# Layer 1 of a CIN tower regrouped to 4 features by 32 hidden rows, with whole fp32 products

## The chip, the cores and the metric

One Trainium2 chip, eight cores (two dies of four). Each core runs the same program on 256 of the 2048 samples. The metric is the device time of the slowest core in microseconds; lower is better.

## The reference, cut to what matters

For every sample, 39 embedding rows of 16 numbers are gathered from 39 tables. Two layers of pairwise products follow, then a small dense tower:

```python
def _cin_layer(h, h0, W, b):
    z = jnp.einsum('bhd,bmd->bhmd', h, h0)
    z = z.reshape(z.shape[0], -1, z.shape[-1])
    y = jnp.einsum('oc,bcd->bod', W, z) + b[None, :, None]
    return jax.nn.relu(y)
...
y0 = _cin_layer(h0, h0, W0, b0)                        # 39 x 39 pairs -> 128 rows
next_hidden, direct0 = (y0[:, :H1, :], y0[:, H1:, :])  # 64 and 64 rows
direct1 = _cin_layer(next_hidden, h0, W1, b1)          # 64 x 39 pairs -> 128 rows
result = jnp.sum(jnp.concatenate([direct0, direct1], axis=1), axis=-1)
...
h = jnp.concatenate([z, dense_ctx], axis=1)
h = jnp.maximum(h @ W_top1 + b_top1, 0.0)              # 208 -> 512
h = jnp.maximum(h @ W_top2 + b_top2, 0.0)              # 512 -> 256
y = h @ W_top3                                         # 256 -> 1
```

## The kernel before, in words

**Tiles.** The 256 samples of a core are cut into nine tiles of 16, 32 (seven times) and 16 samples. A column is a sample and one of its 16 numbers, so a full tile has 512 columns and the first and last have 256. Partitions carry features, pairs or output rows.

**Rows of a tile.** POOL gathers the embedding rows by indirect DMA (`gather`, L420): 80 in all, 10 for a full tile, three tiles ahead. SP writes them to a scratch in HBM (`store`), reads them back as features by columns (`fetch` into `xf`, or `turn` straight from SBUF for the first two tiles), and, for layer 1, spreads them over partitions (`load`, L379): 20 DMAs for a tile, two for each of ten jobs. Each copies two features to 64 partitions, so `xb[:, n]` holds four features of job n. A load of tile u waits for the product of the same job of tile u-1, as `xb` holds one tile.

**Layer 0 (q jobs).** The products of pairs come from squares: a matmul with a 0/1 matrix sums each pair's two features in PSUM (`broadcast`, L652), and ACT squares the sums into `z`. There are 7 chunks of 128 pairs, in jobs q0 to q2 of two chunks and q3 of one. `weigh` (L664) multiplies by the weights and accumulates in `y0p`. ACT then takes ReLU of it (`layer0_out`, L480), writing the 64 hidden rows twice, to both halves of `y2` in PSUM, which has one half for even and one for odd tiles.

**Layer 1 (p jobs).** DVE multiplies `xb` by `y2` (`product`, L563) into `z`, 128 rows by two chunks: a chunk is two features by 64 hidden rows, 20 chunks in ten jobs p0 to p9. `weigh` accumulates in `y1p`; `layer1_out` and `sum_direct1` finish the tile.

**Two ways to multiply in fp32.** A job is *whole* (one fp32 matmul for each chunk, L678) or *split*: ACT copies the fp32r rounding of `z` to `zh` (L540, L477), DVE or POOL computes the rest `zl = z - zh` (`split_low`, L337), and three fp32r matmuls for each chunk (L688, L690, L697) take the place of the fp32 one. The lists `WHOLE_...` and `POOL_...` say which job of which tile goes which way. Before, the first three tiles have 7 whole p jobs, later ones 4, 3 and 2, and the q jobs are split.

**Order.** Each engine walks the same list, written out by hand: in slot t the p jobs of tile t, the q jobs of tile t+1, and at `("x", 0)` the rounding of the features of tile t+2 (`x_high` on ACT, `x_low` on DVE, for the last tiles on POOL). PE issues the broadcast of a job five jobs ahead of its weighing (`LAG`), and `z` is a ring of 7 jobs (`NZ`). `split_low` on DVE follows two jobs behind the product. In the last slot the dense tower of the first 240 samples (`top`, three stages) stands between p jobs, and that of the last 16 follows.

**Start.** The weights of layer 0 are prepared, then the q jobs of tile 0 run alone (`HEAD`). Eight matmuls without use (`WARM`, L739) run ahead of them.

Of the kernel before, what the change touches and what calls it, by code (L numbers as in the profile page):

```python
# [6 lines left out]
F32 = mybir.dt.float32  # L7
# [43 lines left out]
NP1 = (F + 1) // 2  # L51
# [9 lines left out]
LAST_P = ("p", NP1 // 2 - 1)  # L61
NPJ = NP1 // 2


GATHER_AHEAD = 3
POOL_FROM = 3
POOL_FIRST = [("q", 2), ("p", 3), ("p", 5), ("p", 7)]
POOL_LOW = [("q", 0), ("p", 0), ("q", 2), ("p", 5), ("p", 7)]
# [13 lines left out]
NZ = 7  # L82
NX = 3
WARM = 8
WARM_AT = 4
TURNED = 2
W1_HALVES = (slice(0, NP1 // 2), slice(NP1 // 2, NP1))
TURN_AT = (4, 10)
STORE_AT = 7
TOP_LOAD_AT = 3  # L90
Y0_AT = ORDER.index(LAST_Q) + LAG + 1
Y1_AT = 3
# [25 lines left out]

def tile_of(t, job):

    u = t + {"q": 1, "p": 0, "x": 2}[job[0]]
    return u if 0 <= u < NT else None
# [5 lines left out]
ZI = {tj: i for i, tj in enumerate(ZJ)}  # L128

# [13 lines left out]
def whole(t, job):  # L143
    return job in (WHOLE_HEAD if t < 0 else by_slot(t, WHOLE_EARLY, WHOLE_FIRST, WHOLE_LATE, WHOLE_LAST))


def on_pool(t, job):
    return job in by_slot(t, [], POOL_FIRST, POOL_LOW, POOL_LAST) and not whole(t, job)

# [3 lines left out]


# [23 lines left out]
def features(c):  # L178

    n, k = divmod(c, 2)  # L180
    return (4 * n + k, 4 * n + 2 + k if 4 * n + 2 + k < F else 4 * n + k)


# [9 lines left out]
def selections():  # L193

    sel = np.zeros((KX, NQ * P), np.float32)
    for row, h, m in pair_rows():
        sel[h, row] = sel[m, row] = 1
    sel[LOW_AT:LOW_AT + F] = sel[0:F]
    return sel


def dlrm_cin_tower(nc, table, idx_d, qa_d, qb_d, w1_d, sel_d, pairs_d, b0_d, b1_d,
                   t1_d, bt1_d, t2_d, bt2_d, t3_d, dense_d, xtile, out):
    with ExitStack() as ctx:
# [6 lines left out]
        idx_raw = sb("idx_raw", [P, 2, GATHER_FROM[NT]], I32)  # L211
# [4 lines left out]
        sel = sb("sel", [KX, NQ * P], F32R)  # L216
        xb = sb("xb", [P, NPJ, 2, C], F32)
# [21 lines left out]
        with ExitStack() as scratch:  # L239
            selb = sb("selb", [KX, NQ * P], BF16, scratch)  # L240
# [3 lines left out]
            pairs = sb("pairs", [P, NQ, F], F32, scratch)  # L244
        z = sb("z", [P, NZ, 2, C], F32)
        zh = sb("zh", [P, NZ, 2, C], F32R)
        zl = sb("zl", [P, NZ, 2, C], F32R)

# [12 lines left out]
        s_load = [sem(f"s_load{j}") for j in range(NPJ)]  # L261
# [16 lines left out]
        s_pw = sem("s_pw")  # L278
# [8 lines left out]
        s_y2 = sem("s_y2")  # L287
        s_r0 = sem("s_r0")
# [31 lines left out]

        def top_out(stage, k):


            free = (y2[:, NT % 2, :], y0p[:, :])
            if stage == 1:
                return free[k // 2][:, k % 2 * HALF:k % 2 * HALF + EARLY]
            return free[0][:, k * HALF:k * HALF + EARLY] if stage == 2 else free[1][0:1, 0:EARLY]

        def split_low(engine, t, job, s_lo):

            engine.wait_ge(s_hi, N_HI[t, job])
# [15 lines left out]
        def _(sp):  # L347
# [31 lines left out]
            def load(u, n):  # L379

                if u >= 1:
                    sp.wait_ge(s_prod, N_PROD[u - 1, ("p", n)])
                for m in range(2):
                    two = rows(u).rearrange("(f k s) d -> f k (s d)", f=FPAD // 2, k=2)[2 * n + m:2 * n + m + 1, :, :]
                    sp.dma_start(xb[m * H0:(m + 1) * H0, n, :, 0:cols(u)], two.to_broadcast([H0, 2, cols(u)]))\
                      .then_inc(s_load[n], 16)
# [4 lines left out]
            for u in range(NT):  # L391
# [8 lines left out]
                sp.wait_ge(s_store[u % 2], 16 * (u // 2 + 1))  # L400
                for n in range(NPJ):
                    load(u, n)

                    if u == 0 and n < len(TURN_AT):
                        turn(1, range(TURN_AT[n], (TURN_AT + (NG[1],))[n + 1]))
                    if u == 0 and n == STORE_AT:
                        store(1)
                    if u + 2 < NT and n == STORE_AT:
                        store(u + 2)
                if u + 2 < NT:  # L410
                    sp.wait_ge(s_store[u % 2], 16 * (u // 2 + 2))
                    fetch(u + 2)
# [6 lines left out]
        def _(pool):  # L419
# [15 lines left out]
            for t in range(NT):  # L435
                for n, job in enumerate(order(t)):
                    if job[0] == "p" and t + GATHER_AHEAD < NT and job[1] < NG[t + GATHER_AHEAD]:

                        pool.wait_ge(s_prod, N_PROD[t, job])
                        gather(t + GATHER_AHEAD, job[1])  # L440
# [16 lines left out]
        def _(act):  # L457
# [10 lines left out]

            def squares(t, job):
# [6 lines left out]
                if not whole(t, job):  # L476
                    last = act.activation(zh[at], added, ACT.Square)  # L477
                last.then_inc(s_hi, 1)

            def layer0_out(u):  # L480

                act.wait_ge(s_main, N_MAIN[u - 1, LAST_Q])
                if u >= 2:
                    act.wait_ge(s_prod, N_PROD[u - 2, LAST_P])
                if u >= 1:
                    act.wait_ge(s_red0, u)
                c = slice(0, cols(u))
                act.activation(y2[0:H0, u % 2, c], y0p[0:H0, c], ACT.Relu, bias=bias0[0:H0, :])
                act.activation(y2[H0:P, u % 2, c], y0p[0:H0, c], ACT.Relu, bias=bias0[0:H0, :]).then_inc(s_y2, 1)
                act.activation(r0[H0:P, c], y0p[H0:P, c], ACT.Relu, bias=bias0[H0:P, :]).then_inc(s_r0, 1)  # L490
# [41 lines left out]
            for t in range(NT):  # L532
                for n, job in enumerate(order(t)):
# [28 lines left out]
        def _(dve):  # L562
            def product(t, job):  # L563
                i = ZI[t, job]
                k = i % NZ
                dve.wait_ge(s_load[job[1]], 32 * (t + 1))
# [5 lines left out]
                dve.tensor_tensor(z[at], xb[:, job[1], :, c], y2[:, t % 2, c].unsqueeze(1).to_broadcast([P, 2, cols(t)]),  # L572
                                  ALU.mult).then_inc(s_prod, 1)
# [35 lines left out]
            dve.wait_ge(s_pl, 2)  # L609
            dve.tensor_copy(ph[H0:P, NP1 - 1, :], pl[H0:P, NP1 - 1, :].bitcast(F32)).then_inc(s_pl, 1)  # L610
            dve.tensor_copy(pl[0:H0, NP1 - 1, :], ph[0:H0, NP1 - 1, :].bitcast(F32))
            dve.wait_ge(s_pl, 3)
            dve.tensor_scalar(pl[H0:P, NP1 - 1, :], w1s[H0:P, NP1 - 1, :], 0.0, None, ALU.mult).then_inc(s_pw, 1)
            for t in range(NT):
                for n, job in enumerate(order(t)):
# [15 lines left out]
                    if n == Y0_AT + 2 and t + 1 < NT:  # L631
# [19 lines left out]
        def _(pe):  # L651
            def broadcast(t, job):  # L652
# [6 lines left out]
                for j, c in enumerate(chunks(job)):  # L659
                    mm = pe.matmul(sums(t, job)[:, j, 0:cols(u)], sel[:, c * P:(c + 1) * P],  # L660
                                   xt[:, u % NX, 0:cols(u)], start=True, stop=True)
                mm.then_inc(s_bcast, 1)

# [175 lines left out]
```

## Time and profile before

| | |
|---|---|
| median of the runs | 269.33 us (268.13 to 270.86, 3 runs) |
| the profiled execution | 271.0 us |
| span of its slowest core (core 3), first to last instruction | 269.2 us |
| spans of the eight cores | 252.5 to 269.2 us |
| busy in the span, core 3 | PE 205.5 us, DVE 188.1, POOL 156.9, ACT 133.5 |
| moved by DMA | 47.77 MB, of which queue q1 (SP) 45.51 MB |
| chain of waits, share of the span | PE 28%, DMA 20%, POOL 15%, issue 15%, DVE 10% |

Busy shares are means over stages with different limits, so the stages are read one by one. The span is shorter than the execution's time by what lies around it. A matmul's own duration in a list overlaps the next; the spacing in the chain of waits is its price. One fp32 matmul of a chunk leaves two records, so a whole job of two chunks is a piece "x4".

### The profile page before, as it was taken

What the parts mean: (1) busy time and instruction counts of PE and PEld (TensorE: products, weight loads), DVE (VectorE), ACT (ScalarE), POOL (GpSimd) and SP (SyncE); (2) the same over time, 40 slices, a digit from 0 to 9 for tenths busy, and PEclk for the clock granted to TensorE, in tenths of its full rate; (3) what the DMA queues carried; (4) which work ended last, traced back from release to release, by engine and by line L of the source; (5) the groups of instructions that cost most, each with busy time, mean ns of one, the idle gap of its engine ahead of it and who ended that gap; (6) DMA issues with size and microseconds to landing.
All of it is one profiled execution on the core that took longest, in us unless ns stands there. A gap on an engine that the chain in (4) does not pass through costs nothing.

```text
span 269.2 us, 2493 instructions; the slowest of 8 cores (252.5 to 269.2 us)
## 1 busy us (share of the span) xinstructions
PE 205.5 (76%) x771; PEld 144.3 (54%) x771; DVE 188.1 (70%) x187; ACT 133.5 (50%) x178; POOL 156.9 (58%) x113
## 2 busy tenths in 40 slices
PE   0044307598995999799589971799869999997996
PEld 0033206477662665476266640577457867764986
DVE  2013004689996996899299975589987999996911
ACT  1101006677815660973085808446845777463812
POOL 3777720447764556348479987955985376364400
PEclk9996755799999999999959998599959999999999
DMA  5383446579689999999999599969999999992000
GB/s 128 75 217 54 91 99 155 163 181 222 128 178 218 228 226 239 251 245 241 237 242 240 87 221 225 229 124 209 228 233 244 223 237 236 235 216 89 0 2 0
DMA packets 34243, 47.77 MB, mean 177 GB/s; under 512 B 17453, under 2 KB 24268, under 8 KB 34230
## 3 DMA queue, kind: packets, MB, share of 16 engines
q1 hardware_dynamic: 31238, 45.51, 72.8%
q0 software_dynamic: 2560, 0.66, 3.2%
q10 hardware_dynamic: 432, 1.45, 1.7%
q8 instruction: 6, 0.10, 0.2%
q14 instruction: 7, 0.06, 0.1%
HBM read 46.82 MB, written 0.66 MB: 176 GB/s over the span
## 4 chain that ended last, share of the span: by engine, by line
PE 28%; DMA 20%; POOL 15%; issue 15%; DVE 10%; another core or an unknown queue 6%; ACT 5%; SPq 1%; ACTq 0%; DVEq 0%; POOLq 0%
DMA xf<-feature_rows 8%; POOL xg L422 7%; DVE z L572 7%; POOL zl L337 7%; DMA xg<-in_table,idx 6%; DMA feature_rows<-xg 6%; PE y1p L678 5%; PE y1p L697 4%; PE y1p L688 3%; PE y1p L690 3%; PE bb L660 3%; ACT zh L540 2%; PE y0p L678 2%; DVE zl L337 1%
## 5 line engine op out<-in xcount | busy, mean ns | idle before, releaser
L422 POOL DMA_INDIRECT xg<-in_table,idx x80 | 94.3, 1179 | 56.7 <-DVE z L572 39.7
L572 DVE TENSOR_TENSOR z<-xb,y 128x1024 f32<-128x1024 f32 (+1 forms) x90 | 96.5, 1097 | 8.3 <-PE y1p L697 5.0
L337 POOL TENSOR_TENSOR zl<-z,zh 128x1024 fp32r<-128x1024 f32 (+1 forms) x25 | 58.0, 2318 | 36.9 <-ACT zh L540 24.0
L337 DVE TENSOR_TENSOR zl<-z,zh 128x1024 fp32r<-128x1024 f32 (+1 forms) x48 | 67.2, 1401 | 9.2 <-ACT zh L540 5.9
L678 PE MATMUL y1p<-z,w1s 128*128 128x512 f32 (+1 forms) x164 | 69.7, 552 | 0.8 <-ACT r L496 0.8
L540 ACT ACTIVATE zh<-z 128x1024 fp32r<-128x1024 f32 (+1 forms) x49 | 46.4, 961 | 30.5 <-DVE z L572 29.8
L660 PE MATMUL bb<-xt,sel 103*128 103x512 f32 (+1 forms) x61 | 27.4, 529 | 37.1 <-ACT z L475 12.7
L678 PEld LDWEIGHTS y1p<-z,w1s 128*128 128x128 f32 x164 | 31.2, 193 | 21.2 <-issue 16.3
L688 PE MATMUL y1p<-zh,ph 128*128 128x512 f32 (+1 forms) x98 | 41.9, 433 | 0.0
L475 ACT ACTIVATE z<-bb 128x1024 f32<-128x1024 f32 (+2 forms) x35 | 29.5, 845 | 24.2 <-remote 15.9
L660 PEld LDWEIGHTS bb<-xt,sel 103*128 103x128 f32 x61 | 13.4, 235 | 48.1 <-issue 32.4
L690 PE MATMUL y1p<-zh,pl 128*128 128x512 f32 (+1 forms) x89 | 34.8, 396 | 0.0
L697 PE MATMUL y1p<-zl,ph 128*128 128x512 f32 (+1 forms) x89 | 28.4, 393 | 2.7 <-POOL zl L337 2.4
L477 ACT ACTIVATE zh<-bb 128x1024 fp32r<-128x1024 f32 (+2 forms) x33 | 28.6, 867 | 0.0
L688 PEld LDWEIGHTS y1p<-zh,ph 128*128 128x128 f32 x98 | 20.2, 206 | 7.1 <-issue 3.8
L467 ACT ACTIVATE xt<-xf 39x512 fp32r<-39x512 f32 (+1 forms) x9 | 5.2, 579 | 35.2 <-DMA xf<-feature_rows 35.2
L690 PEld LDWEIGHTS y1p<-zh,pl 128*128 128x128 f32 x89 | 18.5, 208 | 5.1 <-issue 1.7
L697 PEld LDWEIGHTS y1p<-zl,ph 128*128 128x128 f32 x89 | 16.6, 199 | 8.1 <-POOL zl L337 4.1
L688 PE MATMUL y0p<-zh,qh 128*128 128x512 f32 (+1 forms) x48 | 19.0, 400 | 0.0
L690 PE MATMUL y0p<-zh,ql 128*128 128x512 f32 (+1 forms) x48 | 18.2, 381 | 0.0
L334 DVE TENSOR_TENSOR zh<-z,zh 32x512 fp32r<-32x512 f32 (+1 forms) x9 | 6.4, 709 | 16.8 <-ACT zh L477 16.5
L732 PE MATMUL bb<-qt,pairs 128*39 128x128 f32 x14 | 3.0, 405 | 16.1 <-issue 16.1
(73 smaller groups left out, 157.8 us busy)
## 6 DMA issues: line engine op xcount, KB each, us to landing
xb<-feature_rows SPq DMA_DIRECT2D x140, 256.0 KB
xb<-feature_rows SPq DMA_DIRECT2D x40, 128.0 KB
xg<-in_table,idx POOLq DMA_INDIRECT x80
w1s<-in_w ACTq DMA_DIRECT2D x2, 640.0 KB
feature_rows<-xg SPq DMA_DIRECT2D x7, 80.0 KB, 3.4
t1s<-in_t SPq DMA_DIRECT2D x1, 512.0 KB
t2s<-in_t SPq DMA_DIRECT2D x1, 512.0 KB
xf<-feature_rows SPq DMA_DIRECT2D x6, 78.0 KB
```

What stands on the lines that cost most here:

```text
L334: engine.tensor_tensor(zh[at], z[at], zh[at].bitcast(F32), ALU.subtract).then_inc(s_lo, 1)
L337: engine.tensor_tensor(zl[at], z[at], zh[at].bitcast(F32), ALU.subtract).then_inc(s_lo, 1)
L422: pool.indirect_dma_start(xg[:, k, :], None, table, bass.IndirectOffsetOnAxis(idx[:, k:k + 1], 0))\
L475: last = act.activation(z[at], added, ACT.Square)
L477: last = act.activation(zh[at], added, ACT.Square)
L540: act.activation(zh[at], z[at], ACT.Copy).then_inc(s_hi, 1)
L572: dve.tensor_tensor(z[at], xb[:, job[1], :, c], y2[:, t % 2, c].unsqueeze(1).to_broadcast([P, 2, cols(t)]), ALU.mult).then_inc(s_prod, 1)
L660: mm = pe.matmul(sums(t, job)[:, j, 0:cols(u)], sel[:, c * P:(c + 1) * P], xt[:, u % NX, 0:cols(u)], start=True, stop=True)
L678: mm = pe.matmul(y[:, c0], (qw if job[0] == "q" else w1s)[:, c, :], z[:, k, j, c0], start=(c == 0), stop=False)
L688: pe.matmul(y[:, c0], wh[:, c, :], high, start=(c == 0), stop=False)
L690: pe.matmul(y[:, c0], wl[:, c, :], high, start=False, stop=False)
L697: mm = pe.matmul(y[:, c0], (wl if last else wh)[:, c, :], zl[:, k, j, c0], start=False, stop=last)
```

## The change

Layer 1 is cut another way. A chunk is now four features by 32 hidden rows: 10 feature groups (`NG1`) by two halves of the hidden rows (`NV`), again 20 chunks in ten jobs; p0 to p4 use the first half, p5 to p9 the second. The features then go to 32 partitions each in `xm`, which holds two tiles: four DMAs for a tile (eight for tile 0), that move 10 features to 32 partitions each. The hidden rows must stand four times over, which a matmul does: `layer0_out` writes them as fp32r to the lower half of `yhl`, DVE's new `y_low` puts the rest into its upper half, and PE's new `spread` adds both by a 0/1 matrix into `y2[:, v]`, which now holds the two halves of one tile.

All jobs but q3 are whole, in all tiles. Only q3 keeps its split. POOL is left with gathers and `x_low` of three tiles. `z` has 9 buffers, `zh` and `zl` have 6 (`NS`). The gathers of a tile stand at products 0, 0, 1, 1, 2 to 7. SP stores and fetches tile u ahead of loading tile u-1. The warming matmuls go, as do the copies that mended the last chunk of the old weights. The stages of the tower write their sums to other PSUM buffers, as the last slot no longer uses `bb` and needs `y2`.

```diff
-NP1 = (F + 1) // 2
+XG, HB = 4, 32
+NG1 = FPAD // XG
+NV = H0 // HB
+NP1 = NV * NG1
+LEFT = P - (FPAD - F) * HB
...
 GATHER_AHEAD = 3
-POOL_FROM = 3
...
+GATHERS_AT = (0, 0, 1, 1, 2, 3, 4, 5, 6, 7)
...
-WHOLE_EARLY = [("p", 0), ("p", 1), ("p", 2), ("p", 4), ("p", 5), ("p", 6), ("p", 8)]
-WHOLE_FIRST = [("p", 0), ("p", 2), ("p", 4), ("p", 8)]
-WHOLE_LATE = [("p", 2), ("p", 4), ("p", 8)]
-WHOLE_LAST = [("p", 0), ("p", 2)]
+WHOLE_EARLY = [job for job in ORDER if job != LAST_Q]
+WHOLE = WHOLE_LATE = WHOLE_EARLY
+WHOLE_LAST = WHOLE_EARLY
...
-NZ = 7
+NZ = 9
+NS = 6
-WARM = 8
...
-STORE_AT = 7
+TURN_AT = (4,)
+Y_LOW_AT = 13
+Y_SPREAD_AT = (0, 3)
-Y1_AT = 3
+Y1_AT = 5
...
+def load_parts(u):
+    return ((0, 2), (2, NG1)) if u == 0 else ((0, NG1),)
+
+def parts(job):
+    return [(c, k0, slice(0, LEFT if job[0] == "p" and c % NG1 == NG1 - 1 else P)) for k0, c in enumerate(chunks(job))]
...
-    sel = np.zeros((KX, NQ * P), np.float32)
+    sel = np.zeros((P, (NQ + NV) * P), np.float32)
...
+    for v in range(NV):
+        for row in range(P):
+            h = v * HB + row % HB
+            sel[h, (NQ + v) * P + row] = sel[H0 + h, (NQ + v) * P + row] = 1
...
-        xb = sb("xb", [P, NPJ, 2, C], F32)
+        xm = sb("xm", [P, 2, NG1, C], F32)
+        yhl = sb("yhl", [P, C], F32R)
...
-            def load(u, n):
-                if u >= 1:
-                    sp.wait_ge(s_prod, N_PROD[u - 1, ("p", n)])
-                for m in range(2):
...
+            def load(u):
+                if u >= 2:
+                    sp.wait_ge(s_prod, N_PROD[u - 2, LAST_P])
+                for part, (g0, g1) in enumerate(load_parts(u)):
+                    for m in range(XG):
+                        one = rows(u).rearrange("(g m s) d -> m g (s d)", g=NG1, m=XG)[m:m + 1, g0:g1, :]
+                        sp.dma_start(xm[m * HB:(m + 1) * HB, u % 2, g0:g1, 0:cols(u)],
+                                     one.to_broadcast([HB, g1 - g0, cols(u)])).then_inc(s_load[u][part], 16)
             turn(0, range(NG[0]))
             store(0)
             turn(1, range(TURN_AT[0]))
-            for u in range(NT):
+            sp.wait_ge(s_store[0], 16)
+            load(0)
+            turn(1, range(TURN_AT[0], NG[1]))
+            store(1)
+            sp.wait_ge(s_store[1], 16)
+            for u in range(2, NT):
+                store(u)
+                sp.wait_ge(s_store[u % 2], 16 * (u // 2 + 1))
+                fetch(u)
+                load(u - 1)
...
+            load(NT - 1)
...
             def layer0_out(u):
                 act.wait_ge(s_main, N_MAIN[u - 1, LAST_Q])
-                if u >= 2:
-                    act.wait_ge(s_prod, N_PROD[u - 2, LAST_P])
                 if u >= 1:
+                    act.wait_ge(s_y2, NV * u)
+                    act.wait_ge(s_ylo, u)
                     act.wait_ge(s_red0, u)
...
+                act.activation(yhl[hidden, c], y0p[hidden, c], ACT.Relu, bias=bias0[hidden, :])
+                act.activation(r0[:, c], y0p[:, c], ACT.Relu, bias=bias0[:, :]).then_inc(s_r0, 1)
...
             def product(t, job):
...
-                if job == ("p", 0):
-                    dve.wait_ge(s_y2, t + 1)
+                if j == 0:
+                    dve.wait_ge(s_y2, NV * t + v + 1)
...
+                dve.tensor_tensor(z[at], xm[:, t % 2, 2 * j:2 * j + 2, c],
+                                  y2[:, v, c].unsqueeze(1).to_broadcast([P, 2, cols(t)]), ALU.mult).then_inc(s_prod, 1)
+
+            def y_low(u):
+                dve.wait_ge(s_r0, u + 1)
+                c = slice(0, cols(u))
+                dve.tensor_tensor(yhl[direct, c], r0[hidden, c], yhl[hidden, c].bitcast(F32), ALU.subtract)\
+                   .then_inc(s_ylo, 1)
...
+            def spread(u, v):
+                pe.wait_ge(s_ylo, u + 1)
+                if u >= 1:
+                    pe.wait_ge(s_prod, N_PROD[u - 1, ("p", (v + 1) * NJV - 1)])
+                pe.matmul(y2[:, v, 0:cols(u)], sel[:, (NQ + v) * P:(NQ + v + 1) * P], yhl[:, 0:cols(u)],
+                          start=True, stop=True).then_inc(s_y2, 1)
...
-            for _ in range(WARM):
-                pe.matmul(bb[:, NB - 1, 0, :], sel[:, 0:P], sel[:, 0:C], start=True, stop=True)
...
             for tj in HEAD:
                 weigh(*tj)
+            spread(0, 0)
+            spread(0, 1)
...
+                    for v in range(NV):
+                        if t >= 1 and i - FIRST_JOB[t] == Y_SPREAD_AT[v]:
+                            spread(t, v)
...
-    w1 = a["L0_rec_W1"].reshape(L0, H, F).transpose(2, 1, 0)
...
+    w1 = a["L0_rec_W1"].reshape(L0, NV, HB, F)
+    w1 = np.concatenate([w1, np.zeros((L0, NV, HB, FPAD - F), w1.dtype)], axis=3)
+    w1 = w1.reshape(L0, NV, HB, NG1, XG).transpose(4, 2, 1, 3, 0).reshape(P, NP1, L0)
```

## Rows read from the trace of the kernel before

**Rows 1.** Spans of cores (us, mean granted clock), and the other die's median

```profile
core 0: 268.5 us, clock 0.903
die 1 (median of its cores): 254.7 us, clock 0.939
```

**Rows 2.** The page's 40 slices of the span, tenths, core 3

```profile
PEclk9996755799999999999959998599959999999999
DMA  5383446579689999999999599969999999992000
```

**Rows 3.** Stages of core 3: us, busy of each engine, clock, DMA share, GB/s

```profile
131.00:160.00 29.00, 23.00 (x73) 15.20 (x73) 24.73 (x20) 15.79 (x19) 22.38 (x14) 0.88 0.90 200
160.00:187.00 27.00, 19.05 (x60) 13.09 (x61) 17.71 (x14) 15.88 (x19) 18.93 (x13) 0.81 0.90 196
187.00:214.00 27.00, 23.76 (x81) 16.80 (x80) 24.09 (x18) 17.26 (x21) 19.25 (x10) 0.87 1.01 231
```

**Rows 4.** Waits of core 3 from 131 to 203 us: total us, times, longest

```profile
ACT xt L467 <- DMA xf<-feature_rows: 20.2, 3, 9.7
```

**Rows 5.** The page's DMA issues: form, count, size

```profile
xb<-feature_rows SPq DMA_DIRECT2D x140, 256.0 KB
```

**Rows 6.** Chain of waits, core 3, 87 to 108 us: start, us, what

```profile
87.40 8.73 DMA xg<-in_table,idx
96.15 7.25 DMA feature_rows<-xg
103.42 4.46 DMA xf<-feature_rows
```

**Rows 7.** Chain of waits of core 3, from 205 to 212 us

```profile
205.41 1.72 PE y1p L678 x4
207.12 0.47 PE bb L660 x2
...
210.40 0.24 PE y0p L688
...
211.81 0.23 PE y1p L688
```

**Rows 8.** Groups of instructions, core 3: count, busy us, mean ns, idle before

```profile
L572 DVE TENSOR_TENSOR z<-xb,y 128x1024 f32<-128x1024 f32 x70 | 83.4, 1215 | 8.1 <-PE y1p L697 5.0 <-issue 1.7 <-PE y0p L697 0.4
L343 DVE TENSOR_TENSOR xt<-xf,xt 39x512 fp32r<-39x512 f32 x5 | 3.4, 685 | 11.0 <-ACT xt L467 11.0
```

**Rows 9.** Chain of waits of core 0, its first 70 us

```profile
24.12 18.48 another core or an unknown queue
...
49.02 0.18 PE y0p L684
...
52.12 0.94 PE bb L660 x2
...
57.10 0.86 PE y1p L678 x4
...
62.40 0.24 PE y0p L684
```

**Rows 10.** Chain of waits of core 3, the last slot

```profile
247.16 0.70 ACT r L496
...
250.59 0.41 PE y L711 x2
...
255.97 3.24 PE y L718 x16
...
261.36 0.90 PE y0p L724 x4
...
262.81 0.25 PE y1p L697 x2
```

**Rows 11.** What reads the biases, core 4: ns min/median/max, first and last start

```profile
L488 ACT ACTIVATE y<-y0p,bias x9: 435/648/649, 28.3 to 225.6; 64x512 f32<-64x512 f32 x7, 64x256 f32<-64x256 f32 x2
```

**Rows 12.** All cores from 207 to 250 us, columns as in rows 3: core 0

```profile
207.00:250.00 43.00, 41.65 (x172) 29.71 (x172) 40.31 (x42) 26.88 (x38) 21.82 (x11) 1.00 0.84 198
```

More of the change, by code:

```diff
@@ L128 @@
 ZI = {tj: i for i, tj in enumerate(ZJ)}
+FIRST_JOB = [min(i for i, tj in enumerate(ZJ) if tj[0] == t) for t in range(NT)]
 def count_upto(chosen):
@@ L143, in whole @@
 def whole(t, job):
-    return job in (WHOLE_HEAD if t < 0 else by_slot(t, WHOLE_EARLY, WHOLE_FIRST, WHOLE_LATE, WHOLE_LAST))
+    return job in (WHOLE_HEAD if t < 0 else by_slot(t, WHOLE_EARLY, WHOLE, WHOLE_LATE, WHOLE_LAST))
 def on_pool(t, job):
-    return job in by_slot(t, [], POOL_FIRST, POOL_LOW, POOL_LAST) and not whole(t, job)
+    return job in by_slot(t, [], POOL_LOW, POOL_LATE, POOL_LAST) and not whole(t, job)
 def has_low(t, job):
     return not whole(t, job) and not on_pool(t, job)
+SPLIT = [tj for tj in ZJ if not whole(*tj)]
+SI = {tj: i for i, tj in enumerate(SPLIT)}
 N_MAIN = count_upto(lambda t, j: True)
@@ L260, in dlrm_cin_tower @@
         s_xf = [sem(f"s_xf{k}") for k in range(2)]
-        s_load = [sem(f"s_load{j}") for j in range(NPJ)]
+        s_load = [[sem(f"s_load{u}_{k}") for k in range(len(load_parts(u)))] for u in range(NT)]
         s_sel = sem("s_sel")
@@ L399, in _ @@
                     sp.dma_start(bt2s[:, :], bt2_d).then_inc(s_top, 16)
[L400 to L412, printed above, removed]
+            load(NT - 1)
             for part, columns in enumerate((slice(0, EARLY), slice(EARLY, B))):
@@ L436, in _ @@
                 for n, job in enumerate(order(t)):
-                    if job[0] == "p" and t + GATHER_AHEAD < NT and job[1] < NG[t + GATHER_AHEAD]:
+                    if job[0] == "p" and t + GATHER_AHEAD < NT and job[1] in GATHERS_AT:
                         pool.wait_ge(s_prod, N_PROD[t, job])
-                        gather(t + GATHER_AHEAD, job[1])
+                        for g in range(NG[t + GATHER_AHEAD]):
+                            if GATHERS_AT[g] == job[1]:
+                                gather(t + GATHER_AHEAD, g)
                     if n == X_LOW_AT and X_POOL <= t + 2 < NT:
@@ L476, in squares @@
                 if not whole(t, job):
-                    last = act.activation(zh[at], added, ACT.Square)
+                    high_free(t, job)
+                    last = act.activation(zh[split_used((t, job))], added, ACT.Square)
                 last.then_inc(s_hi, 1)
@@ L626, in _ @@
                         x_low(dve, t + 2)
+                    if n == Y_LOW_AT and t + 1 < NT:
+                        y_low(t + 1)
                     if n == Y1_AT + 2 and t >= 1:
@@ L659, in broadcast @@
                 for j, c in enumerate(chunks(job)):
[L660 removed]
+                    mm = pe.matmul(sums(t, job)[:, j, 0:cols(u)], sel[0:KX, c * P:(c + 1) * P],
                                    xt[:, u % NX, 0:cols(u)], start=True, stop=True)
                 mm.then_inc(s_bcast, 1)
+            def spread(u, v):
[4 more added lines that the diff above has]
+                          start=True, stop=True).then_inc(s_y2, 1)
             def weigh(t, job):
@@ L666, in weigh @@
                 k, c0 = i % NZ, slice(0, cols(u))
+                if not whole(t, job):
+                    ks = SI[t, job] % NS
                 y, wh, wl = (y0p, qh, ql) if job[0] == "q" else (y1p, ph, pl)
@@ L676, in weigh @@
                         pe.wait_ge(s_prod, N_PROD[t, job])
-                    for j, c in enumerate(chunks(job)):
-                        mm = pe.matmul(y[:, c0], (qw if job[0] == "q" else w1s)[:, c, :], z[:, k, j, c0], start=(c == 0), stop=False)
+                    for c, k0, r in parts(job):
+                        mm = pe.matmul(y[:, c0], (qw if job[0] == "q" else w1s)[r, c, :], z[r, k, k0, c0],
+                                       start=(c == 0), stop=(job[0] == "p" and c == NP1 - 1))
                     mm.then_inc(s_main, 1)
@@ L694, in weigh @@
                     pe.wait_ge(s_lo_v, N_LO_V[t, job])
-                for j, c in enumerate(chunks(job)):
-                    last = job[0] == "p" and c == NP1 - 1
-                    mm = pe.matmul(y[:, c0], (wl if last else wh)[:, c, :], zl[:, k, j, c0],
-                                   start=False, stop=last)
+                for c, k0, r in parts(job):
+                    mm = pe.matmul(y[:, c0], wh[r, c, :], zl[r, ks, k0, c0],
+                                   start=False, stop=(job[0] == "p" and c == NP1 - 1))
                 mm.then_inc(s_main, 1)
```

95 lines of the change are left out of this document (44 added, 51 removed).

## The prediction

> **What bounds the kernel now.** First the spans by core. Core 0 ends at 268.5 us, its die's others within 3 us of it, and the median of the other die is 254.7 [rows 1]. So the slowest core is one of die 0, and its stages are the ones to read. Second the slices of the span [rows 2]: DMA is full from about 75 us to 235 but for one slice, and the granted clock falls three times after 130 us. Third the stages of core 3 [rows 3]: from 131 to 214 us PE is busy 66 of 83 us, at a mean clock of 0.81 to 0.88, and no other engine is full. Fourth who waits there [rows 4]: ACT sits 20.2 us for the features of a coming tile (`xf`). They come late because the copies for layer 1 fill the queue: 20 of 256 KB for a tile [rows 5] are 5.24 MB, or 23 us at the 231 GB/s of [rows 3]; behind them, one chain of gather, store and fetch took 8.7 + 7.3 + 4.5 = 20.4 us [rows 6]. So the middle of the run is bound by transfers, and PE pays with idle time and with the lower of its two clock levels. The first and last third are PE's.
>
> **Prices on PE** at the full clock. A whole job of 512 columns is a piece of 1.72 us, an fp32r matmul 0.235 (two in 0.47), and a split job 1.41 (from 210.40 to 211.81) [rows 7]. So every job that becomes whole costs PE 0.31 us more. That is the price of the change on PE, and I take PE to become the bound everywhere.
>
> **What is freed.** ACT loses its roundings, DVE and POOL their `split_low`. DVE then has in a slot ten products of 1.215 us [rows 8] and five smaller ones (`x_low`, the rest of q3, `y_low`, two sums) of about 0.7 by the nearest row, 0.685 [rows 8]: 15.6 us. POOL has ten gathers. Both are below PE's slot (24.7, below), so none of it lies on the path.
>
> **Transfers.** Bytes for layer 1 halve: 2.62 MB, 11.4 us a tile at 231 GB/s. No row shows 32 partitions as a target. At half that rate it is 23 us, still under a slot of 24.7, so neither end enters the sum; the range's upper part takes the second. Is the cover enough? The last gather of tile t+3 follows product p7 of slot t. With 9 buffers that product can run when four jobs of the slot are weighed, about 8 us in. Issue and the old loaded chain of 20.4 us [rows 6] bring the features at 30 us, 5 us into slot t+1; the first broadcast that needs them is issued five jobs ahead of slot t+2, 16 us into slot t+1. The margin is 11 us. The load of tile t+2 stands behind that fetch on SP's queue, lands some 12 us later, 17 us into slot t+1, and PE weighs from it 3 us into slot t+2: margin 11 us, or none at half the rate. The six weight transfers of the tower follow one such load and use about 5 of these.
>
> **New on the path.** `y_low` and `spread` replace the second copy of `y2`. Within a slot q3 is weighed after six jobs, 10.9 us in; two ACT operations and `y_low` (0.7 each by [rows 8]) end at 13.2; PE reaches `spread` five jobs ahead of the next slot, at 16. Margin 3 us. Each `spread` costs PE an fp32r matmul, 0.235. The gathers put two on some products, which POOL does while PE weighs. DVE waiting for `y_low` holds back p9, which PE needs 8 us later. SP's six `turn` pieces of tile 1 now follow eight loads rather than two; the few us of six more issues lie under a wait of ACT of 18.5 us [rows 9], and without that cover would add to the start. Larger `sel` costs ACT 0.3 us by its columns, ahead of the same wait.
>
> **The sum,** for core 0, which starts last on the path. The start is left as it is: the weighing of the head ends at 49.2 us [rows 9]. Then:
> - first broadcast: 2.9 us later before [rows 9]; `y_low` (0.4 at 256 columns), a spread and its round trip (0.5) less one ACT operation (0.4): 3.4.
> - up to q3 of slot 0: seven broadcasts 1.65, p0 to p2 at 0.86 (256 columns, [rows 9]) 2.6, q0 to q2 5.2, q3 0.2, or 9.6. Before, the same stretch had 8.7 us of work (three split q jobs, 4.2, in place of 5.2) and took 62.6 - 52.1 = 10.5 [rows 9], as the clock was low at its head: 1.8 more. Together 11.4.
> - to q3 of slot 1: p3 to p9 of the half tile 6.0, three whole q and three whole p jobs 10.3, broadcasts and spreads 2.1, q3 0.2: 18.7.
> - five full slots: 10 p and 3 q jobs at 1.72 are 22.4, broadcasts 1.65, spreads 0.47, q3 0.24: 24.7 each, 123.5.
> - to q3 of the half tile 8: 7 + 3 p jobs 17.2, q half 2.6, the rest 1.4: 21.2.
> - the end: seven p jobs 12.0; the wait for ReLU of tile 7, as now, 0.8; ten half jobs 8.6 and a spread 0.2; three stages of the tower 3.2 + 3.2 + 0.9 [rows 10]; from the last weighing at 263.0 to the span's end at 269.2 [rows 10], 6.2. Together 35.2.
>
> 49.2 + 3.4 + 11.4 + 18.7 + 123.5 + 21.2 + 35.2 = 262.6 us, against a slowest span of 269.2: 6.6 less. The profiled execution took 271.0, 1.7 above the median of the runs, so the sum goes against the median: 269.3 - 6.6 = 262.7. I predict **263 us**. Die 1 starts 21 us earlier [rows 11] and gives all of that away only if it waited for loads for more than 20 us, so it doesn't set the time.
>
> **A rule that speaks against this.** From 207 to 250 us core 0's PE was busy 41.65 of 43 us and was granted 1.00 of its clock throughout, the upper of its two levels (1.2 and 2.4 GHz) [rows 12]; this is one of eight rows, and all eight show 1.00. The Trainium skill, TensorE: Matmul & The Clock Gate, Part 1 (the note on a peak-current limiter), says that a die on which three cores run dense matmuls is held to 13/16 of the clock; 213 us of PE's path would then become some 260 by that page's figure. The row speaks against it here: all cores dense for 43 us, and no fall.
>
> **Rivals.**
> 1. *The late start of die 0 shrinks.* ACT waits 18.5 us for something that the trace does not name, up to 42.7 us [rows 9]; on die 1 the same operation (the bias is its operand) runs at 28.3 us and not at 49 [rows 11]. If crowded transfers cause it, fewer loads in that time ease it. For: tile 0's loads halve. Against: the wait begins before any load is issued. A gain of 3 to 10 us on top, 253 to 260 us, where die 1 with its wait for tile 1's load is next. Chance 0.14.
> 2. *Part of the stall stays.* From 131 to 214 us PE is idle for 17 us now (83 less 66) [rows 3]. The features come through the same chain, and four large loads stand in front of the next store. If a third to half of the 17 us stays, with the fall of the clock that goes with it, 5 to 9 us come back: 267 to 272, no change. Chance 0.18.
> 3. *Slower: PE pays the higher price and the whole stall stays.* One mechanism, at one place: ACT's wait for `xf` [rows 4] is set by the gathers' issue and the latency of the chain, not by the loads. Then the 17 us stay on top of the sum: 280 us, and it is slower than now from 9.4 of them (272). For: the chain's three transfers are all still there, one behind the other. It decides from the point where the chain takes 31 us and not 20.4, as the margin is 11. Against: DMA was full while it took 20.4. Chance 0.10.
> 4. *The clock falls under the dense load.* PE's whole path of 213 us runs at a lower level for part of it; each 10 us at the level 0.5 cost 5, and 20 us of it make it slower than before. Against: [rows 12]. The rule above is this rival. Chance 0.03.
>
> **Numbers.** The forecast has 0.55; alone it would reach from 259 to 267 (the head's start of 46 to 49 us between cores, 1 us for the cold start either way, 3 us of small waits). With the rivals: below 252 or above 271 I leave 2 in 10. What a measurement can tell from no change is 1%, 2.7 us. Faster by that (below 266.6): nearly all of the forecast and rival 1, 0.68. Within it: 0.18. Slower: rivals 3 and 4 and a little of 2, 0.14.
>
> **What would show it.** Right: PE busy in nearly all of each slot from the first broadcast to the end, at clock 1.00, slots of 24.7 us, POOL and ACT half idle, DMA under 60% in the middle, no ACT wait for `xf`. Wrong: a stretch of idle PE before `broadcast` (features late) or with DVE waiting for `xm` (loads late); `spread` waiting for `y_low`; a whole job above 1.72 us at clock 1.00; first hidden rows of die 0 well off 49 us, in either direction.

## The result, and the profile after

The changed kernel takes 261.74 us (median of four runs, 260.95 to 263.75), the kernel before 269.56 beside it: a ratio of 0.967, 95% interval 0.957 to 0.977. A fifth execution on record took 258.81. The forecast was 263. In some executions of the later sets two neighbouring cores show a mean clock near 0.85 and the time is 284 to 288 us; the ratios leave those out, though medians of a set can hold them.

The spans of the cores; the two dies now end almost together (before: [rows 1]).

```profile
core 0: 259.6 us, clock 0.928
...
die 0 (median of its cores): 258.2 us, clock 0.938
die 1 (median of its cores): 255.4 us, clock 0.957
```

The page's slices (core 0, tenths; before: [rows 2]). PE is full from the eighth slice to the tower at the end, the granted clock is 1.00 from the twelfth, where a slice shows 9, and DMA is full in one or two slices at a time.

```profile
PE   0408002999999999999999999999999999998996
...
PEclk9977855698899999999999999999999999999996
DMA  6837504894599599559827964892569091000000
```

Two full slots of core 0, from one weighing of q3 to the next: us, busy of PE, PEld, DVE, ACT, POOL, granted clock, DMA share, GB/s (before: [rows 3]).

```profile
78.50:103.20 24.70, 24.70 (x63) 11.78 (x63) 15.18 (x15) 6.61 (x9) 9.54 (x10) 1.00 0.89 171
...
127.80:152.50 24.70, 24.70 (x64) 11.79 (x63) 14.41 (x14) 6.61 (x9) 10.71 (x11) 1.00 0.69 117
```

PE is busy in all of a slot, at its upper level, and a slot is the 24.7 us of the sum; DVE, ACT and POOL lie under it. That is as forecast. What was not: DMA's share is 0.69 to 0.89, not under 0.6. What SP moves is now dearer by the byte, as its queue q1 shows on the two pages (packets, MB, share of 16 engines), before and after:

```profile
q1 hardware_dynamic: 31238, 45.51, 72.8%
```

```profile
q1 hardware_dynamic: 26478, 24.64, 51.6%
```

72.8% of 269.2 us for 45.51 MB is 4.31 us per MB, 51.6% of 259.6 for 24.64 is 5.44. The bytes fall to 54%, the time of the engines to 68%.

The start of core 0 in its chain of waits (start us, us, what; before: [rows 9]):

```profile
24.49 16.47 another core or an unknown queue
...
40.98 0.47 ACT yhl L517
...
42.31 0.60 PE y L705
...
44.56 1.19 PE bb L696 x2
...
51.87 5.15 PE y0p L724 x12
57.02 0.23 PE y0p L731
```

The head is weighed at 25 us and not at 49, and the wait without a name stands behind it now. It ends near where it ended before, at 41 (then 42.7), so here it acted as a wait up to a time, not as a step to be added. Then the clock: right behind this start cores 0 and 1 run at 0.81, between TensorE's two levels of 1.2 and 2.4 GHz, while core 2, on the same die and as busy, is granted 1.00. Columns as above:

```profile
core 0: us, PE busy (x) PEld busy (x) DVE busy (x) ACT busy (x) POOL busy (x), PEclk, DMA share, GB/s
57.50:72.60 15.10, 15.10 (x48) 10.31 (x47) 10.65 (x12) 6.08 (x9) 7.64 (x8) 0.81 0.59 83
...
core 2: us, PE busy (x) PEld busy (x) DVE busy (x) ACT busy (x) POOL busy (x), PEclk, DMA share, GB/s
57.50:72.60 15.10, 15.10 (x55) 10.11 (x54) 11.59 (x13) 6.30 (x9) 7.26 (x9) 1.00 0.66 85
```

Die 1 has its first hidden rows 15 us earlier, weighs slot 0 at 46 us and not at 57, and gives nearly all of that away in slot 1 (28 to 29 us in place of 18.7). In the chain of core 4:

```profile
43.81 20.91 DMA xm<-feature_rows
64.72 0.02 issue
64.74 1.23 DVE z L603
```

The load of tile 1 is issued at 42.4, behind the store and fetch of tile 2, and lands 20.9 us after its last issue.

### The profile page after: what moved, and what is told of

It is laid out like the page before. It is cut to its first block, busy times and chain, and to the rows that moved or that the text cites. A ratio compares the mean times of both kernels' runs of the same rounds, so it can differ in the third digit from the quotient of the medians.

```text
span 259.6 us, 1895 instructions; the slowest of 8 cores (254.7 to 259.6 us)
## 1 busy us (share of the span) xinstructions
PE 221.8 (85%) x644; PEld 123.2 (47%) x644; DVE 129.6 (50%) x145; ACT 63.4 (24%) x96; POOL 82.6 (32%) x88
## 3 DMA queue, kind: packets, MB, share of 16 engines
q1 hardware_dynamic: 26478, 24.64, 51.6%
## 4 chain that ended last, share of the span: by engine, by line
PE 83%; another core or an unknown queue 6%; issue 3%; DMA 3%; ACT 3%; DVE 1%; SPq 0%; ACTq 0%; DVEq 0%
PE y1p L724 54%; PE y0p L724 15%; PE bb L696 6%; DMA qb<-in_qb 3%; PE y L705 2%; PE y0p L762 1%; PE bb L776 1%; PE y L819 1%; ACT ph L540 1%; ACT z L503 1%; PE y0p L731 1%; PE bb L756 1%; PE bb L755 1%; ACT r L524 0%
## 5 line engine op out<-in xcount | busy, mean ns | idle before, releaser
L724 PE MATMUL y1p<-z,w1s 128*128 128x512 f32 (+3 forms) x360 | 150.3, 556 | 0.8 <-ACT r L524 0.8
L603 DVE TENSOR_TENSOR z<-xm,y 128x1024 f32<-128x1024 f32 (+1 forms) x90 | 95.2, 1099 | 29.2 <-PE y1p L724 16.6
L443 POOL DMA_INDIRECT xg<-in_table,idx x80 | 78.7, 984 | 80.4 <-DVE z L603 61.5
L724 PEld LDWEIGHTS y1p<-z,w1s 128*128 128x128 f32 (+1 forms) x360 | 69.9, 196 | 61.4 <-issue 53.0
L503 ACT ACTIVATE z<-bb 128x1024 f32<-128x1024 f32 (+2 forms) x35 | 29.2, 842 | 75.0 <-PE bb L696 74.9
L724 PE MATMUL y0p<-z,qw 128*128 128x512 f32 (+1 forms) x108 | 46.8, 564 | 0.0
L696 PE MATMUL bb<-xt,sel 103*128 103x512 f32 (+1 forms) x61 | 29.3, 559 | 7.3 <-issue 5.9
L724 PEld LDWEIGHTS y0p<-z,qw 128*128 128x128 f32 x108 | 21.4, 200 | 20.2 <-issue 18.8
L705 PE MATMUL y<-yhl,sel 128*128 128x512 f32 (+1 forms) x18 | 13.1, 737 | 17.3 <-DVE yhl L610 17.3
L517 ACT ACTIVATE yhl<-y0p,bias 64x512 fp32r<-64x512 f32 (+1 forms) x9 | 5.7, 635 | 70.9 <-PE y0p L731 50.6
L524 ACT ACTIVATE r<-y1p,bias 128x512 f32<-128x512 f32 (+1 forms) x9 | 5.8, 640 | 16.8 <-PE y1p L724 16.7
L731 PE MATMUL y0p<-zh,qh 128*128 128x512 f32 (+1 forms) x9 | 6.7, 747 | 0.0
```

What stands on the lines that cost most here:

```text
L443: pool.indirect_dma_start(xg[:, k, :], None, table, bass.IndirectOffsetOnAxis(idx[:, k:k + 1], 0))\
L503: last = act.activation(z[at], added, ACT.Square)
L517: act.activation(yhl[hidden, c], y0p[hidden, c], ACT.Relu, bias=bias0[hidden, :])
L524: act.activation(r1[:, 0:cols(u)], y1p[:, 0:cols(u)], ACT.Relu, bias=bias1[:, :]).then_inc(s_r1, 1)
L603: dve.tensor_tensor(z[at], xm[:, t % 2, 2 * j:2 * j + 2, c], y2[:, v, c].unsqueeze(1).to_broadcast([P, 2, cols(t)]), ALU.mult).then_inc(s_ ...
L696: mm = pe.matmul(sums(t, job)[:, j, 0:cols(u)], sel[0:KX, c * P:(c + 1) * P], xt[:, u % NX, 0:cols(u)], start=True, stop=True)
```

## The experiments

Theory A took the prediction's reading: the transfers made the stall in the middle, the halved copies ended it, and whole products are a price on PE. Its rival B: the gain came from the engines that whole products free.

**Five jobs split again**

```diff
-WHOLE = WHOLE_LATE = WHOLE_EARLY
-WHOLE_LAST = WHOLE_EARLY
+SPLIT_P = [("p", n) for n in (1, 3, 5, 7, 9)]
+WHOLE = [job for job in WHOLE_EARLY if job not in SPLIT_P]
+WHOLE_LATE = WHOLE_LAST = WHOLE
...
+POOL_LOW = POOL_LATE = POOL_LAST = [("p", 3), ("p", 7)]
```

> The changed kernel with p1, p3, p5, p7 and p9 split again from slot 1 on (lows of p3 and p7 on POOL, of the others on DVE). Theory A (PE is the bound, the change gained by its transfers, and whole products are now a cost of 0.31 us each): full slots of 23.1 us in place of 24.7, in all 11 to 12 us less, about 250 us. Rival B (the gain came from freeing ACT, DVE and POOL of roundings and rests): PE waits for the split chain, slots stay at 24.7 or grow, 262 us or more.

Measured 254.91 us (250.47 to 258.17), ratio 0.941 (0.933 to 0.949). A full slot of core 0, columns as above:

```profile
96.70:119.70 23.00, 23.00 (x73) 13.56 (x73) 19.44 (x19) 11.34 (x14) 15.95 (x13) 1.00 0.72 138
```

Three such slots have a mean of 23.07 us, four of the changed kernel 24.68: 1.6 us less for five jobs, 0.32 each. So the price of a whole job stands, and PE is the bound in the full slots of the changed kernel. This part of A held, and B's forecast of slots no shorter than 24.7 fell.

**The kernel before, with whole products only**

```diff
-WHOLE_EARLY = [("p", 0), ("p", 1), ("p", 2), ("p", 4), ("p", 5), ("p", 6), ("p", 8)]
...
+WHOLE_EARLY = [job for job in ORDER if job not in (("q", NQ // 2), ("p", NP1 // 2 - 1))]
+WHOLE_FIRST = WHOLE_EARLY
+WHOLE_LATE = WHOLE_EARLY
+WHOLE_LAST = WHOLE_EARLY
```

> The kernel before, with its copies to 64 partitions and its order of transfers, and with every job whole except q3 and p9. Theory A: the transfers of 5.24 MB a tile still bind the middle, ACT still waits about 20 us for xf, and PE pays the price of whole jobs in the first and last third: 268 to 276 us. Rival B: most of the gain shows without the new copies: 260 to 264 us.

Measured 263.07 us (261.28 to 267.05), against 271.31 for the kernel before in the same set: 0.970 by the medians, without an interval, but each of its six executions is below each of the seven beside it (267.74 to 273.98). A's forecast of 268 to 276 fell. Two slots of core 3, columns as above:

```profile
105.80:129.40 23.60, 23.60 (x62) 11.54 (x62) 15.99 (x15) 8.40 (x11) 9.72 (x11) 1.00 1.05 246
157.30:180.90 23.60, 23.60 (x62) 11.55 (x62) 15.38 (x15) 7.87 (x11) 9.81 (x9) 1.00 1.03 231
```

DMA is full with the old copies, and PE is full as well. The waits of core 3 from 78 to 235 us say why (engine, tile, what it waits for: total us, times, longest). First the kernel before, then this one:

```profile
ACT xt L467 <- DMA xf<-feature_rows: 35.2, 5, 9.7
...
PE bb L660 <- POOL xt L343: 11.2, 2, 8.0
...
PE bb L660 <- DVE xt L343: 9.3, 3, 4.2
```

```profile
ACT xt L467 <- DMA xf<-feature_rows: 49.5, 6, 12.0
PE bb L660 <- DVE xt L343: 2.3, 1, 2.3
```

ACT waits *longer* for the features (49.5 us against 35.2), and PE waits 2.3 us for `xt`, which is made of them, against 20.5. So the length of ACT's wait in [rows 4] is no price: much of it is the wait of an engine with nothing else to do. What PE paid for has two sources, as the chain of core 3 in the kernel before shows (start us, us, what):

```profile
111.98 8.34 DMA xg<-in_table,idx
120.34 8.81 DMA feature_rows<-xg
129.16 4.89 DMA xf<-feature_rows
...
163.32 2.35 POOL zl L337
165.81 1.77 POOL xg L422
...
167.86 0.94 POOL xg L422
168.86 1.27 POOL xt L343
170.26 1.19 PE bb L660 x2
```

In slot 4 (29.3 us from weighing to weighing) the features land at 134 us, PE waits for them, and that slot is still 27.9 us here. In slot 5 (33.5 us) `x_low` on POOL stands behind rests and gathers, and that slot falls to 23.6. Over half of PE's 20.5 us, 11.2, is of the second kind.

**The kernel before, with POOL's rests only taken away**

```diff
 def whole(t, job):
-    return job in (WHOLE_HEAD if t < 0 else by_slot(t, WHOLE_EARLY, WHOLE_FIRST, WHOLE_LATE, WHOLE_LAST))
+    pooled = by_slot(t, [], POOL_FIRST, POOL_LOW, POOL_LAST) if t >= 0 else []
+    return job in pooled or job in (WHOLE_HEAD if t < 0 else by_slot(t, WHOLE_EARLY, WHOLE_FIRST, WHOLE_LATE, WHOLE_LAST))
 def on_pool(t, job):
-    return job in by_slot(t, [], POOL_FIRST, POOL_LOW, POOL_LAST) and not whole(t, job)
+    return False
```

> The kernel before, with only those jobs made whole whose rests POOL computed (four or five in each slot from slot 3 on); DVE keeps its own, and the copies to 64 partitions stay. Theory C (POOL's rests hold back the gathers behind them, so that features come late): the long slots of 29 and 32 us vanish, slots are 22.4 to 23.5 us, 256 to 263 us in all. Rival D (the old transfers, or the rests on DVE and the roundings on ACT, make the stall): slots of 28 us and more stay, 266 to 273 us.

Measured 260.01 us (256.54 to 263.34), ratio 0.955 (0.939 to 0.972): with four or five more jobs whole in a slot and the old copies it is no worse than the changed kernel's 0.967. The edit also ends ACT's roundings of these jobs; the run with five splits has five such roundings in a slot and no full slot above 25.5 us, so they alone don't make the stall. C holds for the sum and for slot 5. It doesn't for every slot: on core 3 they are 23.8, 24.3, 30.1, 22.4 and 25.2 us from slot 2 on. In the long one, slot 4, PE waits 5.2 us for features that land at 134 us, with DMA at 1.02 from 112 to 135 us, so D has this slot:

```profile
PE bb L661 <- DVE xt L344: 7.1, 2, 5.2
```

**The new copies alone**

```diff
-WHOLE_EARLY = [job for job in ORDER if job != LAST_Q]
-WHOLE = WHOLE_LATE = WHOLE_EARLY
-WHOLE_LAST = WHOLE_EARLY
+WHOLE_EARLY = [("p", 0), ("p", 1), ("p", 2), ("p", 4), ("p", 5), ("p", 6), ("p", 8)]
+WHOLE = [("p", 0), ("p", 2), ("p", 4), ("p", 8)]
+WHOLE_LATE = [("p", 2), ("p", 4), ("p", 8)]
+WHOLE_LAST = [("p", 0), ("p", 2)]
...
-POOL_FROM = 1
+POOL_FROM = 3
+POOL_LOW = [("q", 2), ("p", 3), ("p", 5), ("p", 7)]
+POOL_LATE = [("q", 0), ("p", 0), ("q", 2), ("p", 5), ("p", 7)]
```

> The changed kernel with the lists of before: the same jobs split in the same slots, the same rests on POOL from slot 3 on. So the new copies, two buffers and the spread stand alone, without whole products. Theory C (POOL's four or five rests of 2.3 us hold back its gathers, so features come late, whatever the copies move): slots of 26 to 30 us in slots 4 to 6, 260 to 268 us in all. Rival G (the halved bytes end the stall by themselves): slots of 22 to 24 us, 248 to 257 us.

Measured 273.80 us (271.58 to 274.60), ratio 1.016 (0.997 to 1.036). In sum the new copies bring nothing by themselves, and G fell. Slots are 27 to 34 us in two places on every core, though not for C's reason: ACT no longer waits for `xf`. Waits of core 0, 78 to 235 us:

```profile
PE y L706 <- DVE yhl L611: 10.2, 4, 3.3
PE bb L697 <- POOL xt L367: 7.6, 1, 7.6
```

PE waits for the new `y_low`, which takes 2.71 us in two slots of every core and 0.69 in most others (why, the run with the start rebuilt shows), and still for `x_low` on POOL.

**Each load twice**

```diff
+                        sp.dma_start(xd[m * HB:(m + 1) * HB, g0:g1, 0:cols(u)],
+                                     one.to_broadcast([HB, g1 - g0, cols(u)])).then_inc(s_again, 16)
```

> The changed kernel with each load of xm issued a second time into a tile that nothing reads, so that 5.24 MB a tile move as before while order and double buffer are the new ones. Theory A1 (the bytes decide): transfers fill about 23 us of a slot of 24.7 plus what stands behind them, features come late, slots grow to 26 to 30 us, 268 to 280 us in all. Theory A2 (the two buffers and the fetch ahead of the load decide, the bytes are hidden): slots stay at 24.7 once started, 260 to 265 us.

Measured 357.82 us (347.17 to 360.16), far above A1's range. Slots are 31 to 42 us, and in the chain of core 4 each transfer is slow, one behind the other on SP's queue:

```profile
211.84 17.01 DMA xg<-in_table,idx
228.87 15.59 DMA feature_rows<-xg
...
253.72 22.61 DMA xm<-feature_rows
```

The queue moves 45.61 MB in 71.2% of 356.0 us, or 5.56 us per MB, so 5.24 MB take some 29 us by this estimate and don't fit under a slot of 24.7; in the old form, at 4.31, they take 22.6. The halving is needed for the new layout. The edit also lets a load wait for the second copies of the one before, and leaves `zh` and `zl` two buffers; core 4's list of waits on SP's queue has none for those copies.

**Two edits of the start.** First the load of tile 1 ahead of the store and fetch of tile 2:

```diff
             sp.wait_ge(s_store[1], 16)
+            load(1)
             for u in range(2, NT):
...
-                load(u - 1)
+                if u > 2:
+                    load(u - 1)
```

> The changed kernel with the load of tile 1 issued ahead of the store and fetch of tile 2. Theory: on die 1 slot 1 (28 us) loses its wait for that load and comes near 18.7 us, so cores 4 to 7 end 8 to 10 us sooner, 245 to 248 us; die 0, which starts at 41 us by its own wait, ends as now, 256 to 260, and the time stays within 1%. Rival: the fetch of tile 2 behind that load comes late instead, and the wait only moves: cores 4 to 7 still end above 253 us.

Measured 264.85 us (263.96 to 268.56), ratio 0.977 (0.968 to 0.985); cores 4 to 7 end at 255.9 to 259.0. The rival was right. The chain of core 4, with the last gather of tile 2, its store and its fetch, now in the crowd of that load:

```profile
35.96 12.91 DMA xg<-in_table,idx
...
48.89 7.02 DMA feature_rows<-xg
...
55.93 1.99 DMA xf<-feature_rows
```

Then the gathers of tile 2 behind the first hidden rows, with the changed kernel itself beside it:

```diff
             for u in range(GATHER_AHEAD):
+                if u == 2:
+                    pool.wait_ge(s_r0, 1)
                 for g in range(NG[u]):
```

> The changed kernel with the ten gathers of tile 2, the last of those issued ahead of slot 0, put behind the first hidden rows (POOL waits for them). Theory E (the unnamed wait of die 0 lasts for as long as POOL issues gathers, 15 of them here, to 26 us): ReLU of tile 0 on cores 0 to 3 runs at 27 to 31 us and not at 41. Rival F (the wait ends at a set time): it runs at 40 to 42 as before, the gathers of tile 2 follow at 42 to 54, slot 1 waits for them, and die 0 ends some 10 us later, 265 to 272 us in all.

> The changed kernel as it is, to stand beside the others of this set: 260 to 264 us by every theory.

The changed kernel: 259.72 us at the lowest, ratio 0.966 (0.953 to 0.979). With the gathers late: 261.50 at the lowest, so no gain in time is shown, but F fell and ReLU comes when E said. Core 0, POOL and then ACT (start us, us, instruction, idle before and what ended it):

```profile
22.57 0.94 POOL L443 DMA_INDIRECT xg<-in_table,idx  x1 [0.30 <-issue]
29.03 1.60 POOL L443 DMA_INDIRECT xg<-in_table,idx  x1 [5.52 <-ACT r L520]
```

```profile
27.94 0.46 ACT L519 ACTIVATE yhl<-y0p,bias 64x256 fp32r<-64x256 f32 x1
```

ReLU of tile 0 runs at 27.9, 26.6, 27.1 and 31.3 us on cores 0 to 3, and not at 41. In the changed kernel POOL issues its last early gather at 36.1 and the ReLU follows at 41.0:

```profile
36.13 0.94 POOL L443 DMA_INDIRECT xg<-in_table,idx  x1 [0.30 <-issue]
```

In this run and the two below that also hold these gathers back, ReLU of tile 0 runs at 23 to 32 us on every core. So the early gathers bring the wait about. That it lasts exactly as long as they do is not shown: on core 0 of the changed kernel beside this run ReLU is at 33.4 us, with gathers issued up to 37.0. What in them holds it is not shown either. The 10 to 14 us gained are lost again in slot 1 (29.6 to 35.3 us on die 0), which now waits for the load of tile 1 as die 1 does.

**Seven jobs split**

```diff
+SPLIT_P = [("p", n) for n in (1, 3, 4, 6, 7, 8, 9)]
...
+POOL_LOW = POOL_LATE = POOL_LAST = [("p", 3), ("p", 6), ("p", 8)]
```

> The changed kernel with seven jobs of a slot split from slot 1 on (p1, p3, p4, p6 to p9; rests of p3, p6 and p8 on POOL). If PE is still the bound: full slots of 22.5 us, 4 to 6 us below the run with five splits (254.9). If DVE (ten products and four rests, 20.6 us of a slot) or the gathers behind POOL's three rests bind: slots stay at 23 us or become uneven, no gain on five splits.

Measured 270.97 us (265.70 to 272.91), worse than five. In the profiled execution cores 0 and 1 are at 0.81 from 56 to 220 us, so the time says little. But core 3, at 1.00 for nearly all of the run, has slots of 24.3 to 29.2 us too until its gathers end, and PE there waits for `y_low` on DVE:

```profile
PE y L704 <- DVE yhl L609: 8.4, 5, 1.8
```

**The start rebuilt, on five splits**

```diff
-    return ORDER_FIRST if t == 0 else ORDER
+    return ORDER_FIRST if t <= 1 else ORDER
```

with the two edits of the start above.

> The changed kernel with five split jobs a slot as in the run with five splits (254.9), the gathers of tile 2 behind the first hidden rows, the load of tile 1 ahead of the store and fetch of tile 2, and p0 to p2 at the head of slot 1 as they are of slot 0. If the start is bound by the gathers on die 0 and by the load of tile 1 behind store and fetch on both: q3 of slot 0 at 44 to 47 us on all cores, q3 of slot 1 at 63 to 68 (74 to 77 now), slots of 23.1 after that, 243 to 249 us. If the features of tile 2 are late instead: slot 1 ends at 73 or later and nothing is gained on five splits, 252 us or more.

Measured 258.14 us (256.88 to 259.56), ratio 0.961 (0.945 to 0.977): slot 0 is weighed at 45 to 47 us on seven cores as expected, slot 1 only at 78 to 82. The features of tile 2 land at 55 to 59 us, and `x_low` of tile 2 stands in slot 0 on DVE, ahead of the products that slot 0 still lacks. Three slots are 24.5 us and not 23.1, and the reason is a row of core 3 beside a row of POOL:

```profile
106.73 2.83 DVE L613 TENSOR_TENSOR yhl<-r,yhl 64x512 fp32r<-64x512 f32 x1 [1.37 <-ACT r L521]
```

```profile
106.65 2.35 POOL L359 TENSOR_TENSOR zl<-z,zh 128x1024 fp32r<-128x1024 f32 x1
```

`y_low` takes 0.69 us where no rest of POOL runs beside it. Here it ends 0.56 us after POOL's rest, as if it had begun when that was done. Products, with one operand in PSUM, keep their 1.22 us beside POOL's rests. The Trainium skill, SBUF — State Buffer, section Who interferes with whom, says that a DVE instruction with two SBUF inputs contends with a GpSimd instruction that reads SBUF, and describes the port pair that they share as an exclusive lock. The trace agrees (2.83 against 0.69 us). The same lengthening stands in the runs above: with seven splits `y_low` takes 2.0 to 2.9 us in four slots on cores 2 to 7, with the copies alone 2.71 in two.

**Five splits, all rests on DVE**

```diff
+POOL_LOW = POOL_LATE = POOL_LAST = []
```

> The changed kernel with p1, p3, p5, p7 and p9 split from slot 1 on, as in the run with five splits, but all five rests on DVE and none on POOL. Theory H (a tensor_tensor of DVE between two SBUF tiles waits while POOL runs a rest, so y_low took 2.8 us beside the rest of p7): y_low is 0.69 us in every slot, slots are 23.1 us on all cores, 248 to 254 us. Rival: DVE, with 21.8 us of work in a slot of 23.1, comes late by itself: PE waits for y_low or the rests, slots of 24 us and more, 255 us or above.

Measured 254.13 us (252.09 to 255.58), ratio 0.937 (0.929 to 0.944). `y_low` is 0.69 us in every full slot, so H is right about the lock. From slot 2 on full slots are 23.0 to 25.0 us but for one of 31.6 on core 1, where a product waits 8.0 us for the load of its tile, which lands 23.4 us after 67.8; against the rests on POOL (0.941) the time isn't different.

**And the features of tile 2 straight from SBUF**

```diff
-TURNED = 2
+TURNED = 3
...
+            load(1)
+            sp.wait_ge(s_xt, 1)
+            turn(2, range(NG[2]))
```

> The kernel of the run before this one (five rests on DVE), and a new start: the gathers of tile 2 behind the first hidden rows, p0 to p2 at the head of slot 1, the load of tile 1 next, and the features of tile 2 turned straight from SBUF, piece by piece, instead of by way of the scratch. If the features of tile 2 (gather 12 us, store 7, fetch 2) were what held slot 1: q3 of slot 1 at 68 to 73 us, 243 to 249 us in all. If the ten issues on SP, 1.3 us each, or the crowd of the load of tile 1 take their place: q3 of slot 1 at 76 or later, nothing gained on the run before this one.

Measured 252.52 us (251.03 to 254.71), ratio 0.934 (0.927 to 0.940): the lowest median, 3.4% below the changed kernel by the two ratios, though not apart from the run before it (0.937). Every full slot from slot 2 on is 23.0 or 23.1 us on every core. The start gained nothing, as the second theory said: slot 1 is weighed at 78 to 81 us, and SP needs 19.5 us for the ten issues beside the load.

```profile
38.65 19.47 SPq L382 DMA_DIRECT2D xf<-xg  x10
```

## Why the prediction came out near, step by step

- **Prices on PE and the slots: right.** Five full slots took 123.3 us (forecast 123.5), the slot ahead of the last 21.2 (21.2), slot 1 on cores 2 and 3, at clock 1.00, 18.7 (18.7). The five splits confirm the price of a whole job.
- **What the stall was: wrong in its cause for the larger part.** The step that failed is "So the middle of the run is bound by transfers", with "none of it lies on the path" under *What is freed*. The new copies alone gave 1.016, whole products alone 0.970, and the end of POOL's rests alone 0.955. Of the 20.5 us that PE waits for `xt` on core 3, 11.2 stood behind POOL, and slot 5 lost its stall with the old copies too. The transfers can fill DMA to 1.05 beside a full PE. Slot 4 did hang on late features: it stayed long with the old copies (27.9 and 30.1 us) and is 24.7 to 25.5 in the changed kernel; whether by fewer bytes or by the new order on SP was not separated. The forecast had the stall go, by whatever cause, so the error did not show in the time; that is luck. It rested on ACT's wait in [rows 4], without the row that says who waited for ACT. And it read DMA as full "but for one slice": [rows 2] has two below 9 after 80 us, at 148 and at 175 us, about the stretch from 147 to 177 in which POOL was busy 26.1 of 30 us.
- **Transfers: margins held, their share did not.** From 80 to 235 us PE waits for nothing but `y_low` (0.5 and 1.1 us on two cores) and once for a ReLU, 0.8. In the execution profiled beside the gathers' run core 1 waits 3.2 us for `y_low`, so the margin of 3 us there does not always hold. DMA is at 0.69 to 0.89 and not under 0.6. ACT on core 4 still waits 10.9 us for `xf`, which costs PE nothing. The price by the byte lies between the two ends that the text took.
- **The start: the mis-sized term.** "The start is left as it is", with 49.2 + 3.4 to the first broadcast: 52.6 forecast, 44.6 measured, 8.0 too much. The wait hangs on POOL's early gathers, and the head moved in front of it. First hidden rows of die 0 well off 49 us were on the prediction's own list of signs of being wrong. This is rival 1's mechanism in part, and its reason (crowded loads) was not it: the loads were the same in the run that moved the gathers.
- **What gave it back.** Slot 0 12.7 us in place of 11.4 (the clock stays at 0.5 until 50.5 us), slot 1 21.2 in place of 18.7 (clock 0.81), the end 36.6 in place of 35.2. So -8.0 + 1.3 + 2.5 - 0.2 + 1.4 is the 3.0 us between the sum, 262.6, and the span, 259.6. The forecast's hit is luck in this: errors of opposite sign made the number good.
- **Die 1** was not to set the time, as it would have to wait for loads for more than 20 us. It lost 10 us in slot 1, in which core 4's products wait for the load; it ends 2.8 us ahead by the medians of the dies. Every edit of the start that freed die 0 met this bound: slot 1 is weighed at 71 to 82 us in all of them.
- **Rival 4** got its level and not its size. The rule (the Trainium skill, TensorE: Matmul & The Clock Gate, Part 1) takes the whole die to 13/16 and keeps it there while the load lasts. The rows differ: they show 0.81 on two neighbouring cores for 15 us, a third of the same die at 1.00 as busy, and all eight at 1.00 from 185 to 213 us with PE busy in all 28 us. The measurement decides: some 2.5 us here.

## What to carry to other kernels

A long wait in the list of waits costs nothing by itself: look for the row in which the engine that sets the end waits for the one that waits, and take the price from there. Take a change of two parts apart both ways (copies alone, products alone) before crediting either. And where PE is the bound, spend the idle engines on cheaper matmuls again, and look at what the rests on POOL lengthen on DVE: two rests a slot or none gave the same time here (0.941 and 0.937).

## What the runs showed of the hardware

- While POOL issued its early gathers, ACT on one die went on from PE's finished work some 16 us late (16.5 on core 0 of the changed kernel); with ten gathers fewer ReLU came at 27 to 31 and not at 41 us. In most profiled executions it was die 0; with the new copies alone it was cores 4 to 7 (slot 0 weighed at 57 us there, at 44 to 47 on cores 0 to 3). Why one die and not the other stays open.
- Issuing a DMA on SP took 0.3 us in quiet stretches and up to 6.1 us beside a large load (the ten issues of 19.5 us above).
- The clock of 0.81 came on two neighbouring cores at a time: 15 us in the changed kernel, 143 us and more in the profiled executions of the runs with seven splits (cores 0 and 1) and without POOL's rests (cores 4 and 5), where the die's other two were at 1.00 for most of it.
